# Segment sums of eight batches by scan, a row table in HBM and an indirect gather, with layer-norm roots on GpSimd

**Profiler page.** One profiled execution on the slowest core, in us unless ns is written; L12 is line 12 of the kernel. 1 busy time (PEld: TensorE's weight loads), 2 busy tenths in 40 slices (PEclk: granted clock), 3 DMA queues, 4 the chain that ended last, 5 costly groups with the idle time before them and its releaser, 6 DMA issues.

```text
span 436.1 us, 5866 instructions
## 1 busy us (share of the span) xinstructions
PE 406.4 (93%) x2029; PEld 340.2 (78%) x2029; DVE 295.0 (68%) x840; ACT 146.8 (34%) x343; POOL 67.7 (16%) x72
## 2 busy tenths in 40 slices
PE   2899999999999899999999999999999999997655
PEld 2787876889868787888888888888888888895335
DVE  5979675677863794476447943774479446789884
ACT  2462322332123453333134533331245333412521
POOL 4000000001404021033050110330401003122000
PEclk9999999999999999999999999999999999999968
DMA  7800000000014000000260000002500000000202
GB/s 225 310 2 0 0 3 0 2 0 2 0 48 129 17 2 1 2 0 2 72 207 10 0 0 0 0 1 71 195 23 0 2 0 3 0 2 0 96 0 98
DMA packets 14055, 16.62 MB, mean 38 GB/s; under 512 B 1616, under 2 KB 9168, under 8 KB 14032
## 3 DMA queue, kind: packets, MB, share of 16 engines
q1 hardware_dynamic: 12288, 13.05, 9.0%
q0 software_dynamic: 1024, 3.15, 2.3%
q10 hardware_dynamic: 720, 0.13, 0.2%
HBM read 8.99 MB, written 7.34 MB: 37 GB/s over the span
## 4 chain that ended last, share of the span: by engine, by line
PE 78%; DVE 15%; ACT 2%; issue 1%; POOL 1%; DMA 1%; ACTq 0%; DVEq 0%; POOLq 0%
PE bank L408 23%; PE bank L410 22%; PE bank L409 22%; PE bank L634 2%; DVE B L1081 2%; PE bank L546 2%; DVE stats L1195 1%; DMA lr<-in_d 1%; DVE lr L1084 1%; DVE X L1081 1%; PE bank L428 1%; PE bank L481 1%; POOL rows L381 1%; PE bank L676 1%; PE bank L675 1%
## 5 line engine op out<-in xcount | busy, mean ns | idle before, releaser
L1081 DVE TENSOR_TENSOR X<-bank,X 128x128 f32<-128x128 f32 (+4 forms) x104 | 41.5, 401 | 53.7 <-ACT B2h L798 34.4
L408 PE MATMUL bank<-Zh,Vh 128*128 128x384 f32 x192 | 66.6, 347 | 2.5 <-DVE B2l L1081 2.5
L409 PE MATMUL bank<-Zl,Vh 128*128 128x384 f32 x192 | 64.9, 338 | 0.0
L410 PE MATMUL bank<-Zh,Vl 128*128 128x384 f32 x192 | 64.9, 338 | 0.0
L408 PE MATMUL bank<-MT_hi,x0h 128*128 128x512 f32 x128 | 52.3, 409 | 0.0
L410 PE MATMUL bank<-MT_hi,x0l 128*128 128x512 f32 x128 | 50.7, 396 | 0.0
L409 PE MATMUL bank<-MT_lo,x0h 128*128 128x512 f32 x128 | 50.5, 394 | 0.0
L814 ACT ACTIVATE Vh<-bank 128x512 fp32r<-128x512 f32 x48 | 28.2, 594 | 59.7 <-PE bank L410 47.2
L408 PEld LDWEIGHTS bank<-Zh,Vh 128*128 128x128 f32 x192 | 36.0, 188 | 7.0 <-DVE B2l L1081 5.0
L798 ACT ACTIVATE B<-bank 128x128 f32<-128x128 f32 x64 | 17.6, 275 | 65.9 <-PE bank L410 65.9
L1081 DVE TENSOR_TENSOR Vl<-bank,Vh 128x512 fp32r<-128x512 f32 x32 | 22.0, 686 | 25.5 <-ACT Vh L814 25.5
(11 more groups left out here) (286 smaller groups left out, 820.8 us busy)
## 6 DMA issues: line engine op xcount, KB each, us to landing
X<-in_x SPq DMA_DIRECT2D x4, 1024.0 KB, 8.2
x_rows<-X SPq DMA_DIRECT2D x12, 256.0 KB, 2.4
out<-X SPq DMA_DIRECT2D x3, 1024.0 KB, 4.8
A<-in_adj SPq DMA_DIRECT2D x2, 512.0 KB, 4.8
out<-X SPq DMA_DIRECT2D x1, 512.0 KB, 3.6
out<-X SPq DMA_DIRECT2D x2, 256.0 KB, 3.1
rows<-x_rows,gidx POOLq DMA_INDIRECT x12, 4.2
irow<-in_src SPq DMA_DIRECT2D x1, 128.0 KB, 10.2
```

Of the source, the lines that this page charges most:

```text
L408: pe.matmul(o, ah, bh, start=start, stop=False)
L409: pe.matmul(o, ah, bl, start=False, stop=False)
L410: return pe.matmul(o, al, bh, start=False, stop=stop)
L1081: return dve.tensor_tensor(o, x_, y_, op)
```

**Old kernel.**

| quantity | before |
| --- | --- |
| time, median of 3 runs (range) | 439.2 us (438.24 to 439.4) |
| profiled execution, its own time | 438.04 us |
| its span in the trace | 436.1 us |
| TensorE matmul busy | 406.4 us (93%), 2029 instructions |
| VectorE busy | 295.0 us (68%), 840 instructions |
| ScalarE busy | 146.8 us (34%), 343 instructions |
| GpSimd busy | 67.7 us (16%), 72 instructions |
| chain that ended last | TensorE 78%, VectorE 15%, ScalarE 2%, GpSimd 1%, DMA 1% |
| mean granted TensorE clock | 0.986 of full speed |

**Reference program.**

```python
h = relu(layernorm(x))
# layer 0: eight Euler steps over the dense adjacency
w_eff = w * clip(d, 0, 1) @ w.T;  alph = sigmoid(alpha)[:, None];  dt = 1 / 8
x0 = h;  h = h @ fc_w.T + fc_b
for _ in range(8):
    h = h + dt * (alph * 0.5 * (adj @ h - h) + h @ w_eff - h + x0)
x = x + h
h = relu(layernorm(x))
# layer 1: attention over 256 edges (src, dst), 4 heads
Xq, Xv = heads(h @ W_lin.T), heads(h @ W_val.T)
e = sum(leaky_relu(Xq[:, src] + Xq[:, dst], 0.2) * a, -1) + log(adj[src, dst] + 1e-8)
attn = segment_softmax(e, src)
Y = segment_sum(attn[..., None] * Xv[:, dst], src, 512)   # edge outputs to nodes
x = x + Y @ W_out.T
```

**Change tried.** For groups 0 and 1 (eight batches) the scatter product is gone. VectorE runs a segmented scan over the weighted edge values (`weigh_sum`), so that the last edge of every source node holds the node's sum. After the output projection ScalarE copies the edge rows to `yf`, SyncE stores them to an HBM table of 257 rows whose row 0 is zero, GpSimd gathers one row for each node (four indirect DMAs, `gather_sums`), and VectorE adds them to X (`add_sums`). `setup_last_edges` makes the node's row number once. Group 2 keeps the scatter product, in the last `body`, and group 3 its end. The root of the layer norm, which was a ScalarE square root, a VectorE reciprocal and a Newton step, becomes one GpSimd power with exponent -0.5. The statistics of the gathered rows are spread between the tiles of `blocks`. TensorE takes two `powers` of the next group ahead of the second cube stage, the output projection moves behind its first tile, and the gather of the edges comes later in the body.

```diff
-        same = sb("same", [GH, E + 1], BF16)
+        same = sb("same", [P, E + 1], BF16)
...
-        lnw = sb("lnw", [P, 6, GB * NT])
+        lnw = sb("lnw", [P, 4, GB * NT])
+        expo = sb("expo", [P, GB * NT])
...
+            yin = sb("yin", [P, NT, W], F32, sums)
...
+            yf = sb("yf", [P, ET, W], F32, leaving)
...
+        yidx = sb("yidx", [P, NT], U32)
+        y_rows = nc.dram_tensor("y_rows", (E + 1, W), F32, kind="Internal").ap()
...
+        def power_bank(g, b, j):
+
+            if b == 0 and j == 2 and not (type(g) is int and g == 0):
+                return PZ[0]
+            return VB[j]
...
-        NORM_STEPS = 8
+        NORM_STEPS = 2
         L2 = NT + NORM_STEPS
...
+            sp.wait_ge(S.tb_step, 3)
+            sp.dma_start(y_rows[0:1, :], urow[8:9, :]).then_inc(S.y_stored, 16)
...
                     for t in range(NT):
                         sp.wait_ge(S.a2_out, g * NT + t + 1)
                         sp.dma_start(x1_rows.rearrange("(p t) (b d) -> t p b d", t=NT, b=GB)[t], X[:, g, :, t, :]).then_inc(S.x1_stored, 16)
+                        if g and t == 0:
+                            sp.wait_ge(S.y_added, g * NT)
+                            sp.wait_ge(S.y_out, g * ET)
+                            sp.dma_start(y_rows[1:E + 1, :].rearrange("(t p) w -> p t w", p=P), yf[:, :, :]).then_inc(S.y_stored, 16)
                 if g:
-                    sp.wait_ge(S.s_out, g * NT)
+                    if g < NG - 1:
+                        sp.wait_ge(S.y_added, (g + 1) * NT)
+                    else:
+                        sp.wait_ge(S.s_out, NT)
                     sp.dma_start(out_d[g - 1], X[:, g - 1, :, :, :]).then_inc(S.stored, 16)
...
-            pool.wait_ge(S.ed_flat, 1)
...
+            def rstd(o, var, count, done, cols=slice(0, GB * NT)):
+
+                pool.wait_ge(var, count)
+                pool.tensor_tensor(o, lnw[:, 3, cols], expo[:, 0:cols.stop - cols.start], ALU.pow).then_inc(done, 1)
+
+            def first_rstd(g):
+                n = GB * NT
+                rstd(rstd1[:, g * n:(g + 1) * n], S.ln1_var, g + 1, S.ln1_std)
...
-                    pool.wait_ge(end_ln[h], L2)
+                    end_rstd(h)
+                    pool.wait_ge(end_std[h], 1)
...
+            def gather_sums(g):
+
+                pool.wait_ge(S.a1_mm, (g + 2) * NT)
+                pool.wait_ge(S.y_stored, (g + 2) * 16)
+                for t in range(NT):
+                    pool.indirect_dma_start(
+                        yin[:, t, :], None, y_rows,
+                        bass.IndirectOffsetOnAxis(ap=yidx[:, t:t + 1], axis=0)).then_inc(y_in[t], 16)
+
             def body(g, last):
                 gather_rows(g)
                 x0_norm(g, 2)
+                row_rstd(g - 1)
                 x0_norm(g, 3)
                 if not last:
                     x0_norm(g + 1, 0)
                 add_bias(g)
                 if not last:
                     x0_norm(g + 1, 1)
...
+            pool.memset(expo[:, :], -0.5).then_inc(S.iota_done, 1)
+            pool.wait_ge(S.iota_done, 9)
+            for g in range(NG):
+                first_rstd(g)
+            pool.wait_ge(S.ed_flat, 1)
+            for t in range(ET):
+                pool.indirect_dma_start(
+                    picked[:, t:t + 1], None, adj.rearrange("n (m o) -> (n m) o", o=1),
+                    bass.IndirectOffsetOnAxis(ap=flat[:, t:t + 1], axis=0)).then_inc(S.ed_picked, 16)
             pool.wait_ge(S.tb_out, 1)
             add_bias(0)
+            pool.wait_ge(S.ln1_std, NG)
+            pool.wait_ge(S.yidx_done, 1)
...
                 mm.then_inc(S.y_mm, 1)
 
...
-                for stage in (1, 2):
-                    for t in range(NT):
-                        cube(0, t, stage)
-                        if stage == 2 and t == 1:
-                            setup_logs()
+                for t in range(NT):
+                    cube(0, t, 1)
+                powers(1, 0, 0, 2)
+                for t in range(NT):
+                    cube(0, t, 2)
+                    if t == 1:
+                        setup_logs()
 
             def body(g, last):
                 l = g - 1
-                powers(g, 0)
+                powers(g, 0, 2, 3)
                 powers(g, 1)
                 blocks(g, 0)
                 powers(g, 2)
-                blocks(g, 1, 0, 2)
+                blocks(g, 1)
                 gather(l, 0)
                 gather(l, 1)
-                blocks(g, 1, 2, NT)
+                powers(g, 3, 0, 2)
                 project(l, 0)
-                powers(g, 3, 0, 2)
+                powers(g, 3, 2, 3)
                 scores(l, 0)
                 gather(l, 2)
                 gather(l, 3)
-                powers(g, 3, 2, 3)
+                blocks(g, 2, 0, 2)
                 project(l, 1)
-                blocks(g, 2)
+                blocks(g, 2, 2, NT)
                 scores(l, 1)
                 blocks(g, 3)
                 cube(g, 0, 1)
@@ -756,18 +815,20 @@
                 spread(l, 0)
                 spread(l, 1)
                 cube(g, 3, 1)
-                project_out(l, 0)
-                project_out(l, 1)
                 if last:
+                    project_out(l, 0)
+                    project_out(l, 1)
                     end_cube(0)
                     end_cube(1)
-                for t in range(NT):
-                    if not last:
+                    for t in range(NT):
+                        scatter(t)
+                else:
+                    powers(g + 1, 0, 0, 2)
+                    cube(g, 0, 2)
+                    project_out(l, 0)
+                    project_out(l, 1)
+                    for t in range(1, NT):
                         cube(g, t, 2)
-                        if t:
-                            scatter(l, t - 1, False)
-                for t in range(0 if last else NT - 1, NT):
-                    scatter(l, t, last)
 
...
-            def row_std(g):
-                act.wait_ge(S.ln2_var, g + 1)
-                act.activation(lnw[:, 4, :], lnw[:, 3, :], ACT.Sqrt).then_inc(S.ln2_std, 1)
...
+                if b == 0 and not last:
+                    act.wait_ge(S.y_stored, (g + 1) * 16)
...
+            def sums_out(g, t):
+                if t == 0:
+                    act.wait_ge(S.y_mm, g * 2 + 2)
+                copy(yf[:, t, :], PL[t][:, :]).then_inc(S.y_out, 1)
...
+                    edge_out(l, t) if last else sums_out(l, t)
...
-                tt(lnw[:, 1, cols], lnw[:, 1, cols], lnw[:, 1, cols], ALU.mult)
+                stt(lnw[:, 1, cols], lnw[:, 1, cols], 0.25, lnw[:, 1, cols], ALU.mult, ALU.mult)
+                ts(lnw[:, 2, cols], lnw[:, 2, cols], 1.0 / D, LN_EPS, ALU.mult, ALU.add)
                 ts(mean_out, lnw[:, 0, cols], 0.5, None, ALU.mult).then_inc(step, 1)
                 dve.wait_ge(step, count + 2)
 
-                stt(lnw[:, 2, cols], lnw[:, 1, cols], D / 4.0, lnw[:, 2, cols], ALU.mult, ALU.add).then_inc(step, 1)
-                dve.wait_ge(step, count + 3)
-                ts(lnw[:, 3, cols], lnw[:, 2, cols], 1.0 / D, LN_EPS, ALU.mult, ALU.add).then_inc(var, 1)
-
-            def norm_rstd(g, count, step, std, rstd_out, cols=slice(0, GB * NT)):
-
-                dve.wait_ge(std, g + 1)
-                dve.reciprocal(lnw[:, 5, cols], lnw[:, 4, cols]).then_inc(step, 1)
-
-                dve.wait_ge(step, count + 4)
-                tt(lnw[:, 0, cols], lnw[:, 5, cols], lnw[:, 5, cols], ALU.mult).then_inc(step, 1)
-                dve.wait_ge(step, count + 5)
-                tt(lnw[:, 0, cols], lnw[:, 0, cols], lnw[:, 3, cols], ALU.mult).then_inc(step, 1)
-                dve.wait_ge(step, count + 6)
-                ts(lnw[:, 0, cols], lnw[:, 0, cols], -0.5, 1.5, ALU.mult, ALU.add).then_inc(step, 1)
-                dve.wait_ge(step, count + 7)
-                tt(rstd_out, lnw[:, 5, cols], lnw[:, 0, cols], ALU.mult).then_inc(step, 1)
-
-                dve.wait_ge(step, count + NORM_STEPS)
+                tt(lnw[:, 3, cols], lnw[:, 1, cols], lnw[:, 2, cols], ALU.add).then_inc(var, 1)
...
+                tt(v, spread_bank(p, last)[:, :], v, ALU.mult).then_inc(S.av_m if totals else S.av_f, 1)
+
+            def weigh_sum(g, p):
+
+                dve.wait_ge(S.av_m, g * 2 + (p + 1))
+                for b in range(2):
+                    mm = scan(vv[:, 2 * p + b, :], same[:, 0:E], vv[:, 2 * p + b, :], 0.0, ALU.mult, ALU.add)
+                mm.then_inc(S.av_f, 1)
 
             def weigh_low(g, p, last=False):
                 dve.wait_ge(S.av_hi, g * 2 + (p + 1))
                 hi_, lo_ = weighted(p, last)
-                low(lo_, vv[:, 2 * p:2 * p + 2, :].rearrange("p b e -> p (b e)"), hi_).then_inc(S.av_lo, 1)
-
-            def edge_out(g, t):
-                dve.wait_ge(S.y_hi, g * ET + (t + 1))
+                low(lo_, valued(p), hi_).then_inc(S.av_lo, 1)
+
+            def edge_out(t):
+                dve.wait_ge(S.y_hi, t + 1)
...
```

(181 more changed lines are left out.)

93 lines of the change are left out of this document (43 added, 50 removed).

**Estimate beforehand.** TensorE was taken to bound the kernel where the change acts. From 439.2 us it took 7.7 for the scatter, 1 for statistics and 1 for roots, and added 1 for the gathers: 430.5 us, range 426.0 to 437.5.

**Outcome.** Run time went up by 2.7%.

The kernel after takes 450.79 us (median of 4 runs, 449.99 to 451.46) against 439.27 us before: a ratio of 1.0267, 95% interval 1.0244 to 1.029. It is 11.5 us slower; the forecast was 430.5 us, in a range that ended at 437.5.

The account below looks back on a forecast made before the run.

Parts of the forecast that it names:

- the charge of 1 us for the gathers: Start of the next body: VectorE takes the gathered sums' adds ahead of low parts TensorE needs; 1 us lost in total.
- strongest rival: Two body starts: row gathers and GpSimd's norm 4 us or more late, VectorE stalls 5 us each; 441.5 us; slower 0.08.
- The scatter's worth, 7.7 us: Groups 0 and 1: removing 32 scatter matmuls at 0.24 us of the chain each saves 7.7 us.
- The statistics, forecast as 1 us of gain: Body after the scatter: spreading VectorE's row statistics, during which TensorE lost 1.2 us in 9, gives back about 1 us.
- The roots, forecast as 1 us of gain at the end: Kernel end: two roots of several VectorE steps and a ScalarE square root become one GpSimd operation each; estimated 1 us saved.

**Why the prediction was wrong.**

**The main cause.** The indirect gathers of the node sums make the kernel slower: with them left out, and VectorE adding a stale tile instead, it took 441.7 us instead of 450.8. How they do it is read from the traces. The store of the first layer's result to HBM, on which the row gathers of the attention layer wait, lands while four gathers of the sums are in flight. The first row gather starts 6.2 us after that store's issue in one body and 5.2 us in the next; it was 2.3 and 2.4 us in the kernel before, and 2.3 and 2.2 us with the sums' gathers left out. GpSimd, in program order, has the layer norm of the next batch behind the row gathers. ScalarE waited 5.4 and 4.1 us for that norm, and the low parts that TensorE needs stood behind it, so TensorE stood still for 4.7 us in one body and 3.4 us in the next. While it stood, its granted clock fell from 1.00 to 0.50, the lower of its two levels (1.2 GHz), and it stayed there until some 5 us after TensorE had work again. That leaving the gathers out gives 9.1 us back was tested; the way over the store, the row gathers and GpSimd's norm was only read from the traces. VectorE has the statistics of the gathered rows ahead of the same low parts and stood 5.4 us for the rows in the first body, but the norm came later still, by 0.66 us, and in the next body by 2.9 us.

**The step that failed** is the charge of 1 us for the gathers. The forecast saw that they land after the next body has begun, but it looked at the adds that wait for them. These adds held nothing: VectorE had done the last one at 230.2 us, when TensorE still had work for four microseconds. What was missed is that two streams share the DMA engines at that moment; the gathers cost 9.1 us. The prediction had this as its strongest rival, the row gathers and GpSimd's norm pushed back by 4 us or more; measured are 6.2 - 2.3 = 3.9 us in one body and 5.2 - 2.4 = 2.8 us in the next, and stalls of 4.7 and 3.4 us where the rival had 5 each. So the rival had the path right. The forecast gave it too small a chance, and its price was too low: 441.5 us, where its own terms (439.2 - 7.7 for the scatter + 1 of charge + 10 of stalls) give 442.5, had no half clock in it, the scatter at too much, and nothing for the new order of the row norms.

The Trainium skill, page "DMA: Bandwidth & Descriptors", section "Queues, rings and completion order", says that every DMA engine takes turns between the queues that have work, a packet at a time. The trace agrees as far as it goes: the store on one queue landed later while the other was full, and with the gathers' bytes cut to a quarter 60% of its delay stayed. No run here shows the turns themselves.

**The scatter's worth, 7.7 us, was too high.** With 24 of the 32 matmuls left out of the kernel before, 4.2 us fell, 0.18 us for each where the chain of waits has 0.24. TensorE's idle time grew by 0.8 us in that run. The rest of the difference is not shown; the clock of that run, 0.972 to 0.980, is that of most executions of the kernel before.

**The statistics, forecast as 1 us of gain, became a loss.** Spreading them did shorten the first blocks of the body without sums (TensorE idle 0.72 us in 9 against 1.18). But the row norms came to stand together in front of the low part of a power, and ScalarE's ReLU of those rows in front of its copy of the same power, so the loss moved to the next blocks, about 2 us in each of three bodies. Moving the norms and ReLUs behind the powers and between the blocks gave back 4.4 us (441.7 to 437.4 us, gathers left out in both).

**The roots, forecast as 1 us of gain at the end, were a gain.** With all of them put back on ScalarE and VectorE the kernel took 454.2 us instead of 450.8, and 444.5 instead of 441.7 with the gathers left out. The end's two alone were not measured. The price of the power itself, 2.93 us for 16 elements in each partition, was not in the forecast; it is paid on an engine that has the time, and VectorE is freed of 7.7 us of work.

**The clock was left out.** The forecast took full clock for granted because the rows before showed 1.00 in both windows of the bodies. From the median clock and span of the executions, the part not granted was about 9 us before, 14 us after and 10.5 us with the gathers left out. (The two profiles show 6.1 and 15.7 us; that of the kernel before was among the best of its executions.) The Trainium skill, page "TensorE: Matmul & The Clock Gate", Part 1, tells that the lower level is the default and activity is what lifts it; here the trace agrees: the fall came during stalls of 4.7 and 3.4 us, and not in the bodies of the kernel before, whose waits at the same stage were of 0.6 us and less. Shorter stalls did not always cost the clock: with the gathers left out, a stall of 1.9 us in one body was followed by some 3.4 us at half clock, and one of 1.8 us at the same place of the next body by none.

**What stays open.** The kernel took 20.3 us more than forecast. The gathers explain 8.1 (9.1 less the charge of 1), the row norms 5.4 (4.4 of loss for 1 of gain), the scatter 2.1 (an estimate of 5.6 for 7.7), and the roots gave 2.4 more than forecast, so some 7 us of it stay open. They show in the run with the gathers left out and the norms spread, 437.4 us: TensorE's idle time is 35.0 us there against 29.7 before. The last body gains a wait of 1.4 us for the weighted low parts, since ScalarE's copy for the second pair of batches now stands behind the last middle tile, and in two of the runs a stretch at half clock follows it. That was seen in the traces, not tested. The cost of the scans was not tested either.

**What to carry to other kernels.**

Work that leaves the busiest engine by way of HBM is paid in the latency of whatever else is in flight there, so look up which transfer lands in the same microseconds and who waits for it, not only whether the new data come in time. In an engine that runs in program order, put work that waits for a DMA behind the work that feeds the bottleneck: here it was GpSimd, busy for only 22% of the span, whose norm stood behind the gathers. A stall of a few microseconds on TensorE can cost more than its length, because the matmuls behind it may run at half clock: the one of 4.7 us here was followed by 4.6 us at half clock, an estimated 2.3 us more.

**What the runs showed of the hardware that was not expected.**

- A GpSimd power over 128x16 float32 took 2.93 us, and over 128x8 1.64 us, while a GpSimd subtraction over 128x512 elements took 1.04 us (1.36 for another tile).
- A 256 KB store to HBM was followed by its reader at most 2.3 us after its issue when alone, 6.2 and 5.2 us beside four gathers of 2 KB rows (128 rows each), and 4.7 and 4.5 us beside four gathers of 512 B rows, which began 1 us earlier.
- Eight gathers of 128 rows each held the DMA engines for an estimated 141 us (summed over 16 engines) with rows of 2 KB and 131 us with rows of 512 B.
- TensorE's granted clock fell to 0.50 during stalls of 4.7 and 3.4 us, and was back at 1.00 some 5 us after the matmuls had begun again.
